# A cross-attention and mixture-of-experts layer: score units in the opening, row placement and GpSimd's constants

### What is the reference?

```python
x = x + _L0_xattn_ref(_layernorm(x), ctx_512, Wq, Wkv_expand, Wout)
#   qp = q @ Wq.T ; k, v = split(latent @ Wkv_expand.T)
#   scores = einsum('bhqd,bhkd->bhqk', qh, kh) / sqrt(16), causal; softmax; @ vh; @ Wout.T
x = x + _L0_ffn_ref(_layernorm(x), gate_w, w_gate, w_up, w_down, sw_gate, sw_up, sw_down)
#   top 4 of 16 experts per token (capacity 128), silu(x@w_gate)*(x@w_up)@w_down, plus a shared expert
```

### What was edited?

Score units of batch 0 follow `("k", 2)` at once, and the five jobs x2, q2, v2, x3 and v3 stand between them, after units 1, 3, 5, 7 and 9. The idle products ahead of `("k", 0)` go from 9 to 11. A row slot no longer takes 16 neighbouring partitions but every sixth of 96. GpSimd makes batch 2's low key part ahead of both paddings and moves the chain of 15 constants from ahead of its first mask to a place behind batch 0's last mask, between two zero-filling DMAs and the third. ScalarE and VectorE take over the new order: VectorE's split of batch 2's keys stands behind the first maxima.

```diff
-KEEP_BUSY = {("k", 0): 9, ("q", 0): 3, ("x", 1): 2, ("s", 0, 0): 4}
+KEEP_BUSY = {("k", 0): 11, ("q", 0): 3, ("x", 1): 2, ("s", 0, 0): 4}
...
+OPENING_FILL = {1: (("x", 2),), 3: (("q", 2),), 5: (("v", 2),), 7: (("x", 3),), 9: (("v", 3),)}
...
-    steps.extend([("k", 0), ("x", 0), ("q", 0), ("k", 1), ("v", 0), ("x", 1), ("q", 1), ("v", 1),
-                  ("k", 2), ("x", 2), ("q", 2), ("x", 3), ("v", 2)])
+    steps.extend([("k", 0), ("x", 0), ("q", 0), ("k", 1), ("v", 0), ("x", 1), ("q", 1), ("v", 1), ("k", 2)])
     for u in range(3 * NG):
         steps.append(("s", 0, u))
-        if u == 4:
-            steps.append(("v", 3))
+        steps.extend(OPENING_FILL.get(u, ()))
...
-                    sp.dma_start(rows[HD * slot:HD * slot + HD, b % ROW_BUFS],
+                    sp.dma_start(rows[slot:SPLIT_ROWS:SLOTS, b % ROW_BUFS],
...
             last_part("q", 1)
+            last_part("k", 2)
             pad_rows(q_rows, 1, ROW_BUFS, 0.0)
-            last_part("k", 2)
             pad_rows(k_rows, 1, ROW_BUFS, ONE_PAIR)
             constant(nc.gpsimd.memset(zero_rows[:], 0.0))
-            link(nc.gpsimd.memset(cst[:], 1.0))
...
-            constant(nc.gpsimd.memset(four[:], MARK))
+            def late_constants():
+                link(nc.gpsimd.memset(cst[:], 1.0))
...
+                constant(nc.gpsimd.memset(four[:], MARK))
...
                         pool.dma_start(out[T:T + CAP], zero_rows[:]).then_inc(zeros_stored, 16)
+                        late_constants()
...
             normalise(2)
+            std_of(3)
             copy_q(1)
             copy_v(1)
-            std_of(3)
+            copy_k(2)
             copy_x(2)
             normalise(3)
-            copy_k(2)
+            copy_q(2)
+            copy_v(2)
             copy_x(3)
-            copy_v(2)
-            copy_q(2)
             copy_v(3)
...
             stats_of(3)
+            split(1, 1, "q")
             scale_of(3)
-            split(1, 1, "q")
-            split(2, 0, "k")
             for u in range(NS):
                 maxima(0, u)
+                if u == 0:
+                    split(2, 0, "k")
```

More of the change, by code:

```diff
@@ L41 @@
 K_SLOTS = ((0, 3, 5), (1, 4), (2,))
+SLOTS = 6
 ROW_BUFS = 3
-SPLIT_ROWS = 6 * HD
+SPLIT_ROWS = SLOTS * HD
 SHIFT_ROWS = 3
@@ L567, in _ @@
             last_part("q", 1)
+            last_part("k", 2)
             pad_rows(q_rows, 1, ROW_BUFS, 0.0)
-            last_part("k", 2)
             pad_rows(k_rows, 1, ROW_BUFS, ONE_PAIR)
             constant(nc.gpsimd.memset(zero_rows[:], 0.0))
-            link(nc.gpsimd.memset(cst[:], 1.0))
-            link(nc.gpsimd.affine_select(out=cst[:], in_=cst[:], compare_op=ALU.is_gt, fill=0.0,
-                                         base=0, pattern=[[1, P]], channel_multiplier=-1))
-            link(nc.gpsimd.tensor_copy(above_b[:], cst[:]))
@@ L577, in _ @@
[L577 to L590, removed]
@@ L591, in _ @@
-            link(nc.gpsimd.memset(cst[:], 1.0))
-            link(nc.gpsimd.tensor_copy(tok_vals[:, :, :, 2], v))
-            link(nc.gpsimd.memset(key[:], MARK))
-            constant(nc.gpsimd.memset(four[:], MARK))
+            def late_constants():
+                link(nc.gpsimd.memset(cst[:], 1.0))
+                link(nc.gpsimd.affine_select(out=cst[:], in_=cst[:], compare_op=ALU.is_gt, fill=0.0,
+                                             base=0, pattern=[[1, P]], channel_multiplier=-1))
+                link(nc.gpsimd.tensor_copy(above_b[:], cst[:]))
+                link(nc.gpsimd.iota(cst[:], pattern=[[1, P]], base=1, channel_multiplier=0,
+                                    allow_small_or_imprecise_dtypes=True))
+                link(nc.gpsimd.tensor_copy(slot_iota[:], cst[:].unsqueeze(2).to_broadcast([P, CAP, NT])))
+                link(nc.gpsimd.iota(spare_row[:], pattern=[[0, 1]], base=T, channel_multiplier=1,
+                                    allow_small_or_imprecise_dtypes=True))
+                link(nc.gpsimd.iota(minus_slot[:], pattern=[[0, 1]], base=0, channel_multiplier=-1,
+                                    allow_small_or_imprecise_dtypes=True))
+                link(nc.gpsimd.iota(cst[:], pattern=[[0, P]], base=0, channel_multiplier=1,
+                                    allow_small_or_imprecise_dtypes=True))
+                v = cst[:].rearrange("p (t e) -> p t e", t=NT)
+                link(nc.gpsimd.tensor_copy(tok_vals[:, :, :, 0], v))
+                link(nc.gpsimd.iota(v, pattern=[[P, NT], [0, E]], base=-T, channel_multiplier=0,
+                                    allow_small_or_imprecise_dtypes=True))
+                link(nc.gpsimd.tensor_copy(tok_vals[:, :, :, 1], v))
+                link(nc.gpsimd.memset(cst[:], 1.0))
+                link(nc.gpsimd.tensor_copy(tok_vals[:, :, :, 2], v))
+                link(nc.gpsimd.memset(key[:], MARK))
+                constant(nc.gpsimd.memset(four[:], MARK))
```

### What does the profiler show before the change?

One profiled execution on the slowest core, in us unless ns is written; L12 is line 12 of the kernel. 1 busy time (PEld: TensorE's weight loads), 2 busy tenths in 40 slices (PEclk: granted clock), 3 DMA queues, 4 the chain that ended last, 5 costly groups with the idle time before them and its releaser, 6 DMA issues.

```text
span 204.3 us, 3906 instructions
## 1 busy us (share of the span) xinstructions
PE 183.2 (90%) x1362; PEld 137.0 (67%) x1362; DVE 127.8 (63%) x360; ACT 80.0 (39%) x173; POOL 97.5 (48%) x129
## 2 busy tenths in 40 slices
PE   7887988989897999899989997998999999999980
PEld 2665645766574777578846684796878877677860
DVE  2584589697769457993484746878675554353054
ACT  3565722656266425651278412512133322432000
POOL 7816998577345102730054100033588888777002
PEclk9999999999999999999999999999999999999999
DMA  6769999993199969730861066955135444554776
GB/s 169 181 133 130 129 125 132 131 129 65 56 262 299 137 115 275 241 103 5 267 214 51 3 189 208 282 168 173 55 77 73 61 89 88 77 77 53 185 253 205
DMA packets 22459, 28.94 MB, mean 142 GB/s; under 512 B 2457, under 2 KB 17801, under 8 KB 22441
## 3 DMA queue, kind: packets, MB, share of 16 engines
q1 hardware_dynamic: 18944, 23.06, 51.6%
q0 software_dynamic: 3184, 5.38, 13.5%
q10 hardware_dynamic: 313, 0.27, 0.5%
HBM read 15.91 MB, written 6.42 MB: 109 GB/s over the span
## 4 chain that ended last, share of the span: by engine, by line
PE 31%; DMA 12%; POOL 7%; issue 7%; DVE 6%; ACT 1%; DVEq 1%; POOLq 0%; ACTq 0%
DMA odd_d<-y_rows,tok_i 9%; PE s_ps L1495 9%; PE m_ps L1511 4%; DMA xn_t<-odd_d 3%; PE m_ps L1453 3%; PE o_ps L1415 3%; POOL out L636 2%; POOL q_parts L624 2%; PE m_ps L1571 2%; POOL odd_d L636 2%; DVE top L926 2%; PE m_ps L1477 2%; PE t_ps L1399 2%; PE m_ps L1430 1%; POOL k_parts L624 1%
## 5 line engine op out<-in xcount | busy, mean ns | idle before, releaser
L561 POOL TENSOR_SCALAR_AFFINE_SELECT probs<-probs 128x256 f32<-128x256 f32 (+1 forms) x48 | 23.2, 486 | 42.1 <-ACT probs L702 40.8
L926 DVE TENSOR_REDUCE top<-s_ps 128x2 f32<-128x512 f32 (+1 forms) x48 | 32.1, 686 | 5.5 <-PE s_ps L1365 4.9
L702 ACT ACTIVATE probs<-t_ps 128x512 f32<-128x512 f32 x48 | 27.6, 597 | 8.3 <-PE t_ps L1399 6.0
L1495 PE MATMUL s_ps<-xn_t,sgu 128*128 128x256 f32 (+1 forms) x96 | 23.5, 384 | 0.7 <-DVE s_mid L1011 0.7
L1399 PE MATMUL t_ps<-q_rows,k_rows 128*128 128x256 bf16 (+1 forms) x128 | 19.6, 247 | 1.9 <-ACT probs L702 1.1
L1495 PEld LDWEIGHTS s_ps<-xn_t,sgu 128*128 128x128 f32 (+1 forms) x96 | 16.5, 182 | 3.9 <-DVE s_mid L1011 1.1
L1362 PE MATMUL s_ps<-mask_b,ident_b 128*128 128x256 bf16 (+1 forms) x48 | 15.0, 312 | 4.0 <-DVE top L926 3.6
L1365 PE MATMUL s_ps<-k_rows,q_rows 128*128 128x128 bf16 (+1 forms) x128 | 18.4, 246 | 0.0
L624 POOL DMA_INDIRECT xn<-xn_d,tok_i x4 | 3.9, 980 | 24.4 <-DVE tok_i L1104 23.8
L1399 PEld LDWEIGHTS t_ps<-q_rows,k_rows 128*128 128x128 bf16 x128 | 10.1, 98 | 6.4 <-ACT probs L702 2.9
L766 ACT ACTIVATE xg_t<-t_ps 128x256 f32<-128x256 f32 x16 | 6.1, 384 | 20.3 <-PE t_ps L1589 19.5
(11 more groups left out here) (191 smaller groups left out, 392.0 us busy)
## 6 DMA issues: line engine op xcount, KB each, us to landing
k_rows<-k_parts SPq DMA_DIRECT2D x24, 128.0 KB, 8.2
q_rows<-q_parts SPq DMA_DIRECT2D x24, 128.0 KB, 8.9
k_rows<-in_w_dn SPq DMA_DIRECT2D x12, 176.0 KB
out<-xs SPq DMA_DIRECT2D x8, 256.0 KB, 2.2
wgu_early<-in_w_gu SPq DMA_DIRECT2D x4, 352.0 KB
q_rows<-in_w_gu SPq DMA_DIRECT2D x4, 352.0 KB
v_ones<-in_w_gu SPq DMA_DIRECT2D x4, 352.0 KB
probs<-in_w_gu SPq DMA_DIRECT2D x4, 352.0 KB
```

Of the source, the lines that this page charges most:

```text
L561: nc.gpsimd.affine_select(out=v, in_=v, compare_op=ALU.is_ge, fill=0.0, base=0, pattern=[[0, v.shape[1]], [1, P]], channel_multiplier=-1). ...
L702: t_ring.emptied(nc.scalar.activation(probs[:, g % 2, u, :], t_ring.bank(job)[:], ACT.Exp, scale=HD ** -0.5), job)
L926: s_ring.emptied(nc.vector.tensor_reduce(dst, src, AX.X, ALU.max), job)
L1495: last = nc.tensor.matmul(s_ring.bank(("gu", b, c))[0:size, S * half:S * half + S], sgu[:, hc, half, at:at + size], xn2_t[:, hc, S * b:S * ...
```

### How fast was the old version?

| | |
|---|---|
| median of 3 runs | 204.12 us (203.25 to 207.0) |
| the profiled execution | 206.07 us, of which its span is 204.3 us |
| PE busy in the span | 183.2 us (90%) |
| VectorE / ScalarE / GpSimd busy | 127.8 / 80.0 / 97.5 us |
| first score unit of batch 0 | 24.94 us after the span's start |
| first st unit of batch 0 | 36.57 us |

### Faster or slower?

The kernel now needs 1.3% less time.

The changed kernel takes 201.41 us (median of 4 runs, 200.68 to 202.28) against 204.31 for the kernel before (median of 4, 203.25 to 207.0). The ratio is 0.9871, with a 95% interval of 0.9823 to 0.9918: faster, by less than the 2% that the verdict asks for, so the verdict is "same". Medians in this document are of all executions, and ratios with their intervals of the fast ones alone, without those more than 1.5% above the fastest of the same kernel. The profiled execution took 200.8 us, its span 199.1 us; the one of before took 206.07 and 204.3.

What follows compares the result with a forecast made beforehand. PE, busy 90% of the span and running a fixed list, was taken as the bound. Terms -1.0 - 1.9 + 0.4 = -2.5 us from 204.12 gave 201.6 us, range 199.4 to 205.6; likeliest verdict no change.

Steps and rivals of the forecast that it cites:

- Part 1, the clock: Opening, PE: two more idle products close the gap, so the clock rises earlier; -1.0 us, bounds +0.2 and -1.3.
- Rival 1: Opening, PE: the clock does not rise earlier, +0.16 in place of -1.0, so 202.8 us; chance 0.26.
- Part 2, the rows: Row DMAs: at or under 0.64 us each, issue sets the pace; batch 0's last lands at 20.5, not 23.4.
- Rival 2: Row DMAs: transfers do not get faster, rows land at 23.4; 205.6 us, or 204.4 with early clock; chance 0.13.
- Part 3, the order: Opening, score units: first unit at 20.6 instead of 24.94, first st unit at 34.6 instead of 36.57; -1.9 us.
- rival 3: Opening: PE and VectorE waits vanish (-3.6), the constants cost nothing; -4.6 in all, 199.5 us; chance 0.14.
- Part 4, the constants: GpSimd: 15 constants behind batch 0's masks make batch 1's first mask 0.9 us late; +0.4 us, bounds 0 and +0.9.
- The carry to the end: Whole kernel: a shift of the first st unit (36.57 us before) was taken as carried through to the end.

Runs made afterwards that it cites:

- a_products9: Changed kernel with 9 instead of 11 idle products ahead of `("k", 0)`: 203.0 us, ratio 0.9887 to the kernel before.
- a_products9b: The changed kernel with 9 instead of 11 idle products, run a second time: 202.39 us, ratio 0.9852 to the kernel before.
- a_neighbours: Changed kernel with each row slot on 16 neighbouring partitions again, as before: 206.15 us, ratio 1.0093 to the kernel before.
- a_split_again: Repeat run: changed kernel with k2's split behind the fourth maxima, query padding earlier, constants behind batch 1's last mask: 199.76 us, ratio 0.9738.
- a_consts_batch1: Changed kernel with the 15 constants behind batch 1's last mask instead of batch 0's: 200.58 us, ratio 0.9822 to the kernel before.
- b_products11: Kernel before with 11 instead of 9 idle products and nothing else: 204.44 us, ratio 0.9982.
- b_stride_products11: Kernel before with the new row placement and 11 idle products, old job order: 203.77 us, ratio 0.996.

### Why was the prediction right?

The forecast of 201.6 us stands against 201.41, a difference of −2.9 us where −2.5 was forecast (204.31 for before here). That 201.6 and 201.41 lie 0.2 us apart is in part luck. The interval of the ratio leaves 1.7 to 3.6 us for the gain, and the two later comparisons of the same kernels give medians 3.15 and 4.6 apart. In the traces the gain is larger than the forecast, −3.75 us at the first x2 turn, because the terms for the clock and for the landing were too small.

**Part 1, the clock: right in direction, with the cause read wrong.** `("k", 0)` lasts 1.10 us, and the first query lead DMA is issued 1.3 us earlier (10.83 instead of 12.14), where −1.0 was taken. But the trace of before was one of the late cases: in `a_products9` and `a_products9b` the clock rose without the extra products. The reason given, that the closed gap lets the clock rise, is refuted by the gaps of 1.22 and 1.98 us ahead of a fast `("k", 0)`. Rival 1, by which the clock rises at its own beat, was true in part of the runs. "TensorE: Matmul & The Clock Gate" of the Trainium skill, in its section on the HAM clock gate, says that the number of slow products differs from run to run, and the traces agree: 1.10 and 2.04 us for the same four products.

**Part 2, the rows: right, and the size was the forecast's largest miss.** The forecast took 3.3 us from issue to landing, from a DMA that had none ahead of it. The new placement makes each transfer itself shorter, and that term was not carried through: it is 2.4. That is 0.9 of the 1.2 us by which the first score unit came before the forecast (18.44 against 19.6, the value with the clock's gain). Rival 2, transfers no faster, is out by the landing line, and `a_neighbours` shows what it would have cost. `("k", 0)` takes 1.10 us there, so the rival's value with the early clock is the one to compare: 204.4, or +0.3 us, where the run has +2.1 (206.15 against 204.05 on its chip). Its path was the one described, rows late and nothing for PE to do in between, but it left out the clock that fell behind the stall, 1.6 us. That 206.15 lies near the rival's other value, 205.6 with a late clock, is chance.

**Part 3, the order: the mechanism and the size were right.** From the first score unit to the first st unit the forecast was 11.5 + 1.7 + 0.8 = 14.0 us, and the trace has 13.97. Unit 3 waits 1.04 us on maxima where 1.3 was forecast. The waits did not vanish (rival 3), but `a_split_again` shows that 1.0 us of them could: the forecast saw this wait and did not ask what VectorE did 2 us later.

**Part 4, the constants: right.** +0.41 us between the first st unit and the first x2 turn, with the forecast at +0.4, and in `a_consts_batch1` it is gone. The statement that taking the constants out of the opening gains nothing fits the traces and was not tested by itself.

**The carry to the end** holds: −4.16 us at the first st unit, with +0.41, gives −3.75 at `("x2", 0)` (66.31 to 62.56). From there on the two profiled executions differ by 1.45 us more, to the span's −5.2. The source view of the up products (ns min/median/max, first and last start) of `b_products11`, a trace of the old order, shows that most of this is not the change:

```profile
L1601 PE MATMUL s_ps<-probs,xg_t x16: 459/459/462, 177.4 to 185.6; 128*128 128x352 f32 x16
```

It reaches its last up product 45.3 us after the first (140.3), as the changed kernel does (136.2 to 181.5), while the profiled execution of before took 46.4 (140.0 to 186.4). Against `b_products11` the changed kernel is 4.1 us ahead at the first x2 turn (66.66 to 62.56) and at the last up product, and 3.9 at the end of the span (203.0 to 199.1).

The forecast carried the 1.95 us by which the profiled execution of before lies above the median through unchanged. That was the weakest step, and what belongs in its place stays open. One could think that the median execution of before has the early clock, so that the clock's 1.0 to 1.3 us are no gain over it. The two traces of the old order with an early clock speak against that reading as it stands: the clock falls again at 20 us, and their first st units start at 37.01 and 37.20, later than 36.57. It would need executions of the old order in which the clock rises early and stays. The runs of `b_products11` hint at such: seven list a mean granted clock of 0.985 to 0.990 and take 203.98 to 205.36 us, five list 0.995 to 0.998 and take 202.69 to 204.2, and its trace is one of the seven. No trace shows one of the five. What is shown is that the traced executions differ by 3.9 to 5.2 us and the medians by 2.9 to 4.6.

**The parts are not a sum.** The placement alone gives nothing, nor the products alone, nor both (0.4%, not told from none), and order, products and constants without the placement cost about 2 us (206.15 against 204.05 on the same chip). All together give 2.6 to 4.0 us, by the three ratios of the changed kernel. The order needs early rows, early rows need the order, and in the traces the early clock is kept only where PE has no stretch of waits behind it: it is lost in `b_products11`, `b_stride_products11` and `a_neighbours`. The order with neither of the other two parts was not run. The prediction priced the order with the rows already early, and so allowed for most of it; it did not see that the clock can be lost again behind a stall.

### What carries over to other kernels?

A faster transfer pays only when the consumer's fixed job order lets it start on arrival, so change both, and measure each with and without the other. Put work that has no hurry into the longest wait of its engine, and not into one that it exactly fills: 15 constants cost 0.4 us in waits of 3.3 and 2.2 us and nothing ahead of a longer one, and 1.1 us of VectorE work gained 1.0 us by moving from ahead of a maxima that PE waited for into an idle stretch 2 us later. Before a forecast is set against one profiled execution, ask where that execution is slower than its siblings.

### What did the runs show of the hardware?

- **Rows that alternate.** DMAs of 16 partitions by 8 KB into 16 neighbouring partitions moved 128 to 132 GB/s at a share of 1.11 to 1.13 and landed 5.4 to 6.1 us after their issue; into every sixth of 96 they moved 202 to 205 GB/s at 0.70 to 0.71 and landed after 2.3 to 2.4. SyncE's issue step of 0.64 us is then the limit. "SBUF — State Buffer" of the Trainium skill, in the section "Door 1: The DMA port swizzle", gives 104 GB/s for 16 neighbours; here it was some 25% more, and the ranking is as that page says.
- **The clock falls behind a stretch of waits.** Full clock and PE busy 0.98 of 4 us, then 0.50 for 6.8 us (`a_neighbours`); busy 2.30 of 4 us, then 0.50 for 3.4 us (`b_products11`). A stall is paid twice: with it, products of 1.95 us took 2.73 to 3.54.
- **The clock also falls in stretches in which PE counts as busy,** at 143 to 144 us in some runs and not in others of the same kernel, for 1.7 us of the total; the cause is open.
- **VectorE's cast beside a GpSimd memset.** The cast of k2's rest (128x512, float32 to bf16) takes 2.04 us in the traces of all four kernels with the old order, in which GpSimd clears `q_rows` at that time, and 0.43 in those with the new order, in which the clearing does not stand beside it. The trace of the kernel before, VectorE and then GpSimd:

```profile
23.09 2.04 DVE L910 CAST k_parts<-rest 128x512 bf16<-128x512 f32 x1
```

```profile
21.34 3.51 POOL L518 MEMSET q_rows<- 32x4096 f32 x1
```

The cast ends at 25.13, 0.28 us after the memset (24.85). Two more pairs tell a wait from mere slowness, since the cast begins at another point of GpSimd's instruction in each. Each pair shows VectorE and then GpSimd; the first is of the kernel before, the second of the changed kernel:

```profile
35.60 0.84 DVE L910 CAST q_parts<-rest 128x512 bf16<-128x512 f32 x1
35.55 0.62 POOL L592 CAST tok_vals<-cst 128x128 bf16<-128x128 f32 x1
```

```profile
36.58 1.06 DVE L916 CAST k_parts<-rest 128x512 bf16<-128x512 f32 x1
36.21 1.16 POOL L553 TENSOR_TENSOR q_parts<-rest,q_parts 128x512 bf16<-128x512 f32 x1
```

They last 0.84 and 1.06 us and end 0.27 us after GpSimd's instruction (36.17 and 37.37). So the cast waits for the end of what GpSimd has begun, and the profile shows that as a longer instruction. "SBUF — State Buffer" of the Trainium skill, in the section "SBUF: two separate sides", says that a VectorE operation in a mode that uses two ports and one of GpSimd share a pair of ports, which the one that starts first holds for its whole instruction; the trace agrees with that.

The forecast priced this split at 0.43 for the cast, from one that had no such neighbour, and was right by luck, because the change also takes the neighbour away. With the split beside the clearing it would cost 1.6 us more, an estimate from the two lengths.
